# Layer-1 form 0 by load from the fifth pair, layer-2 Relu and sums in one, six GpSimd chunks in the eighth

### What does this kernel compute?

```python
B, M, D = (512, 32, 16)
LAYERS = [64, 64, 64]
x0 = embeddings            # rows gathered from 32 tables by ids, (B, M, D)
xk = x0
outs = []
for W in (W0, W1, W2):
    xk = relu(einsum('bmd,bhd,mhk->bkd', x0, xk, W))
    outs.append(sum(xk, axis=2))
z = concatenate(outs, axis=1)                # (B, 192)
h = concatenate([z, dense_ctx], axis=1)
h = maximum(h @ W_top1 + b_top1, 0.0)
h = maximum(h @ W_top2 + b_top2, 0.0)
y = h @ W_top3
```

### Which lines change?

For the pairs 4 to 7 (the fifth to the eighth) form 0 of layer 1 is no longer made by TensorE's select, but by a DMA load from x_sb and two ScalarE copies; one buffer, xj0_form, now serves all such loads in turn. The Relu of layer 2 of pairs 0 to 5 and its sums over D become one step, an accumulating Relu from PSUM for each sample, and TensorE's next use of result[2] waits for it. The sums of layer 0 for pairs 0 and 1, and of layer 1 for pair 0, move from VectorE to ScalarE; those of layer 0 for the later pairs are done in two halves, ahead of and behind the form copies and loads. The load of layer 2's form 1 is issued ahead of the Relu of the pair before. GpSimd makes 6 chunks of stage (1,7) instead of 4, VectorE 10 instead of 12.

```diff
--- before.py
+++ after.py
@@ -52,15 +52,17 @@
 
 LAYERS = [_stage for _stage in STAGES if _stage[0] > 0]
 LAYERS.remove((2, 0))
-SELECTED = [_stage for _stage in LAYERS if _stage[0] == 1 and _stage[1] < NP - 1]
+SELECTED = [_stage for _stage in LAYERS if _stage[0] == 1 and _stage[1] < 4]
 BY_LOAD = [_stage for _stage in LAYERS if _stage not in SELECTED]
 
 HALVES = 3
 
+SUMMED = NP - 3
+
 
 def pool_chunks(n, p):
 
-    few = {(1, 0): 0, (1, 1): 0, (2, 0): 0, (2, 5): 4, (2, 6): 6, (2, 7): 6, (2, 8): 4}
+    few = {(1, 0): 0, (1, 1): 0, (2, 0): 0, (2, 5): 4, (1, 7): 6, (2, 6): 6, (2, 7): 6, (2, 8): 4}
     return few.get((n, p), 4 if n == 1 else 2)
 
 
@@ -180,8 +182,6 @@
         hidden2 = from_spare(N2 * EARLY_COLUMNS).rearrange("p (k c) -> p k c", k=N2)
         late1 = from_spare(N1 * LATE).rearrange("p (k c) -> p k c", k=N1)
         late2 = from_spare(N2 * LATE).rearrange("p (k c) -> p k c", k=N2)
-
-        xj0_last = z_square
         y_sb = h_form[0:1, 0].rearrange("o (t b) -> o t b", t=2)
 
 
@@ -204,7 +204,6 @@
         index_ready = sem("index_ready")
         rows_gathered = [[sem(f"rows_gathered_p{p}_t{t}") for t in range(2)] for p in range(NP)]
         xj0_loaded = [sem(f"xj0_loaded_t{t}") for t in range(2)]
-        xj0_last_loaded = [sem(f"xj0_last_loaded_t{t}") for t in range(2)]
         left0_copied = sem("left0_copied")
         x0_stored = [[sem(f"x0_stored_p{p}_t{t}") for t in range(2)] for p in range(NP)]
         x0_repeated = [[sem(f"x0_repeated_p{p}_t{t}") for t in range(2)] for p in range(NP)]
@@ -428,20 +427,36 @@
                         elif (n + 1, p - 1) in SELECTED:
                             act.wait_ge(selected, SELECTED.index((n + 1, p - 1)) + 1)
                         for t in range(2):
-                            if n == 1 and p > 1:
-                                act.wait_ge(xj0_loaded[t], 16 * (p - 1))
+                            if (n + 1, p - 1) in BY_LOAD:
+                                act.wait_ge(xj0_loaded[t], 16 * (BY_LOAD.index((n + 1, p - 1)) + 1))
                             act.wait_ge(xj1_loaded[n][t], 16 * p)
                 nc.scalar.activation(x_sb[n][:, 0:columns(p)], result_of(n, p)[:, 0:columns(p)], ACT.Relu
                                      ).then_inc(x_ready[n], 1)
 
-            def sum_d(n, p, copied):
+            def sum_d(n, p, first, end):
 
                 act.wait_ge(x_ready[n], p + 1)
+                if p > 2:
+                    act.wait_ge(x_summed[2], p - 2)
+                for b in range(first, end):
+                    rows = slice(D * b, D * b + D)
+                    done = nc.scalar.activation(x_sb[2][:, rows], x_sb[n][:, rows], ACT.Copy,
+                                                accum_out=d_sums[:, n, START[p] + b:START[p] + b + 1])
+                if end == SAMPLES[p]:
+                    done.then_inc(x_summed[n], 1)
+
+            def relu_x3(p):
+
+                act.wait_ge(z_vector_used, vector_after((2, p)))
+                if p > 0:
+                    act.wait_ge(x_summed[2], p)
+                act.wait_ge(x_summed[0], p + 3)
+                act.wait_ge(x_summed[1], 1)
                 for b in range(SAMPLES[p]):
                     rows = slice(D * b, D * b + D)
-                    done = nc.scalar.activation(copied[:, rows], x_sb[n][:, rows], ACT.Copy,
-                                                accum_out=d_sums[:, n, START[p] + b:START[p] + b + 1])
-                done.then_inc(x_summed[n], 1)
+                    done = nc.scalar.activation(x_sb[2][:, rows], result[2][:, rows], ACT.Relu,
+                                                accum_out=d_sums[:, 2, START[p] + b:START[p] + b + 1])
+                done.then_inc(x_summed[2], 1)
 
             def load_xj1(n, p):
 
@@ -460,27 +475,22 @@
             def load_xj0(n, p):
 
                 act.wait_ge(x_ready[n - 1], p + 1)
-                if n == 1:
-                    act.wait_ge(z_square_used, NP)
-                elif p > 1:
-                    act.wait_ge(left0_copied, 2 * BY_LOAD.index((2, p - 1)) + 2)
+                load = BY_LOAD.index((n, p))
+                if load > 0:
+                    act.wait_ge(left0_copied, 2 * load)
                 for t in range(2):
                     rows = x_sb[n - 1][K * t:K * t + H, 0:columns(p)]
-                    home, loaded = (xj0_form, xj0_loaded) if n == 2 else (xj0_last, xj0_last_loaded)
-                    act.dma_start(home[:, t, 0:columns(p)], rows.unsqueeze(1).broadcast_to([H, DELTAS, columns(p)])
-                                  ).then_inc(loaded[t], 16)
+                    act.dma_start(xj0_form[:, t, 0:columns(p)],
+                                  rows.unsqueeze(1).broadcast_to([H, DELTAS, columns(p)])
+                                  ).then_inc(xj0_loaded[t], 16)
 
             def copy_xj0(n, p):
                 before = LAYERS[LAYERS.index((n, p)) - 1]
                 for t in range(2):
-                    if n == 2:
-                        act.wait_ge(xj0_loaded[t], 16 * p)
-                    else:
-                        act.wait_ge(xj0_last_loaded[t], 16)
+                    act.wait_ge(xj0_loaded[t], 16 * (BY_LOAD.index((n, p)) + 1))
 
                     act.wait_ge(z_vector_ready, 2 * VECTOR_AT[(*before, 1)] + 1 + t)
-                    home = xj0_form if n == 2 else xj0_last
-                    nc.scalar.activation(left[:, 0, t, 0:columns(p)], home[:, t, 0:columns(p)], ACT.Copy
+                    nc.scalar.activation(left[:, 0, t, 0:columns(p)], xj0_form[:, t, 0:columns(p)], ACT.Copy
                                          ).then_inc(left0_copied, 1)
 
             def top_block(n, t, pairs, ready):
@@ -528,34 +538,40 @@
             for p in range(NP - 1):
                 if p < 2:
                     copy_xj1(1, p)
-                if p > 1:
+                    sum_d(0, p, 0, SAMPLES[p])
+                else:
                     copy_xj0(2, p - 1)
                 copy_h(p + 1)
                 relu(1, p)
-                if p > 0:
+                if p == 0:
+                    sum_d(1, 0, 0, SAMPLES[0])
+                elif (1, p + 1) in SELECTED:
                     load_xj0(2, p)
                 if p > 0:
                     copy_xj1(2, p - 1)
                 relu(0, p + 1)
-                if p + 1 == NP - 1:
+                if (1, p + 1) in BY_LOAD:
                     load_xj0(1, p + 1)
                 load_xj1(1, p + 1)
-                if p + 1 == NP - 1:
+
+                if 2 <= p + 1 < NP - 1:
+                    sum_d(0, p + 1, 0, SAMPLES[p + 1] // 2)
+                if (1, p + 1) in BY_LOAD:
                     copy_xj0(1, p + 1)
-                if p > 1:
-                    sum_d(2, p - 2, x_sb[2])
-                if p == 1:
-                    load_xj1(2, p)
+                if p in (1, NP - 2):
+                    copy_xj1(1, p + 1)
+                if (1, p + 1) in BY_LOAD:
+                    load_xj0(2, p)
+                load_xj1(2, p)
+                if 2 <= p + 1 < NP - 1:
+                    sum_d(0, p + 1, SAMPLES[p + 1] // 2, SAMPLES[p + 1])
+                if 1 < p < NP - 2:
+                    copy_xj1(1, p + 1)
                 if p > 0:
-                    copy_xj1(1, p + 1)
-                    if p + 1 < NP - 1:
-                        if p > 1:
-                            act.wait_ge(x_summed[2], p - 1)
-                        sum_d(0, p + 1, x_sb[2])
-                        act.wait_ge(x_summed[0], p + 2)
-                    relu(2, p - 1)
-                if p != 1:
-                    load_xj1(2, p)
+                    if p - 1 < SUMMED:
+                        relu_x3(p - 1)
+                    else:
+                        relu(2, p - 1)
 
             last = NP - 1
             copy_xj0(2, last - 1)
@@ -601,7 +617,7 @@
         @block.vector
         def _(dve):
             def sum_d(n, p):
-                dve.wait_ge(x_ready[n], p + 1)
+                dve.wait_ge(x_ready[n], p + 1 if n < 2 else p - SUMMED + 1)
                 nc.vector.tensor_reduce(d_sums[:, n, START[p]:START[p + 1]],
                                         x_sb[n][:, 0:columns(p)].rearrange("p (b d) -> p b d", d=D),
                                         AXIS.X, ALU.add).then_inc(x_summed[n], 1)
@@ -660,13 +676,10 @@
             for p in range(NP):
                 for k in range(len(vector_units(1, p))):
                     products(1, p, k)
-                    if k == 1:
-                        if p < 2 or p == NP - 1:
-                            sum_d(0, p)
-                        if p == 1:
-                            sum_d(1, 0)
-                        if p == NP - 1:
-                            sum_d(2, p - 2)
+                    if k == 1 and p == NP - 1:
+                        sum_d(0, p)
+                    if k == 2 and p == NP - 1:
+                        sum_d(2, p - 2)
                 if p + 1 < NP:
                     products(0, p + 1, 0)
```

(7 more changed lines are left out.)

### What does the profiler show before the change?

How to read it: one execution, slowest core, us unless ns; L and a number is a source line. 1 busy time by engine, 2 the same in 40 slices (tenths; PEclk the granted TensorE clock), 3 DMA queues, 4 the chain that set the end, 5 groups by cost and what they waited for, 6 DMA issues and landing times.

```text
span 326.8 us, 4693 instructions
## 1 busy us (share of the span) xinstructions
PE 295.5 (90%) x1468; PEld 110.5 (34%) x1468; DVE 267.2 (82%) x120; ACT 143.5 (44%) x860; POOL 243.9 (75%) x161
## 2 busy tenths in 40 slices
PE   0098787986999999999999999999999999999996
PEld 0054342331334333333333333333333334333444
DVE  0037799989999999999999999999999887980402
ACT  1001210328338626672587258725971395212102
POOL 5777777779979888897889788979881995948000
PEclk9999999999999999999999999999999999999999
DMA  6295977979665958399829772987185503300000
GB/s 207 35 271 100 354 179 214 384 180 348 258 129 118 393 186 177 33 346 374 161 46 335 285 126 66 307 325 142 28 264 224 135 26 70 84 12 2 0 0 0
DMA packets 55089, 56.57 MB, mean 173 GB/s; under 512 B 37927, under 2 KB 43849, under 8 KB 51865
## 3 DMA queue, kind: packets, MB, share of 16 engines
q1 hardware_dynamic: 42088, 40.87, 38.3%
q10 hardware_dynamic: 8880, 14.36, 17.3%
q0 software_dynamic: 4096, 1.06, 3.0%
HBM read 41.46 MB, written 2.10 MB: 133 GB/s over the span
## 4 chain that ended last, share of the span: by engine, by line
PE 72%; DVE 10%; POOL 6%; issue 5%; DMA 4%; ACTq 1%; ACT 1%; SPq 0%; DVEq 0%; POOLq 0%
PE result L702 65%; DVE z_vector L634 7%; POOL gathered_rows L352 6%; DVE z_vector L642 2%; DMA r_forms<-x_rows 2%; PE left L752 2%; ACTq L456 1%; PE result L776 1%; PE y_psum L776 1%; PE result L782 1%; PE y_psum L782 1%; DMA x_rows<-gathered_rows 1%; DMA gathered_rows<-table,row_index 1%; DMA ids_all<-ids 1%; PE left L838 1%
## 5 line engine op out<-in xcount | busy, mean ns | idle before, releaser
L702 PE MATMUL result<-z_vector,w_sb 128*64 128x512 f32 (+2 forms) x1072 | 211.2, 542 | 10.2 <-DVE z_vector L642 5.0
L634 DVE TENSOR_TENSOR z_vector<-left,r_forms 128x4096 f32<-128x4096 f32 (+3 forms) x44 | 168.5, 3877 | 4.2 <-PE result L702 2.0
L352 POOL DMA_INDIRECT gathered_rows<-table,row_index x128 | 121.4, 948 | 37.5 <-issue 36.2
L368 POOL TENSOR_TENSOR z_pool<-r_forms,xj_forms 128x2048 f32<-128x2048 f32 (+1 forms) x28 | 121.9, 4377 | 17.3 <-DMA xj_forms<-x_sb 11.7
L702 PEld LDWEIGHTS result<-z_vector,w_sb 128*64 128x64 f32 x1072 | 74.8, 137 | 141.7 <-issue 115.6
L642 DVE TENSOR_TENSOR z_vector<-left,r_forms 128x2048 f32<-128x2048 f32 (+4 forms) x51 | 86.9, 1765 | 22.3 <-DMA r_forms<-x_rows 18.7
L442 ACT ACTIVATE x_sb<-x_sb 128x16 f32<-128x16 f32 x360 | 71.5, 200 | 6.4 <-issue 6.4
L442 ACT ACTIVATION_READ_ACCUMULATOR x_sb<-x_sb 128x1 f32 x360 | 67.3, 187 | 0.0
L702 PE MATMUL result<-z_pool,w_sb 128*64 128x512 f32 (+1 forms) x224 | 48.6, 574 | 0.0
L434 ACT ACTIVATE x_sb<-result 128x512 f32<-128x512 f32 (+2 forms) x27 | 14.9, 551 | 62.9 <-PE result L702 62.7
L416 ACT ACTIVATE left<-xj_forms 128x512 f32<-128x512 f32 (+2 forms) x36 | 18.6, 545 | 29.3 <-DMA xj_forms<-x_sb 13.2
(11 more groups left out here) (42 smaller groups left out, 46.8 us busy)
## 6 DMA issues: line engine op xcount, KB each, us to landing
r_forms<-x_rows SPq DMA_DIRECT2D x24, 1024.0 KB, 7.3
r_forms<-x_rows SPq DMA_DIRECT2D x8, 768.0 KB, 6.7
xj_forms<-x_sb ACTq DMA_DIRECT2D x24, 256.0 KB, 4.3
h_form<-x_rows SPq DMA_DIRECT2D x12, 256.0 KB, 5.2
xj_form<-x_sb ACTq DMA_DIRECT2D x12, 256.0 KB, 4.0
gathered_rows<-table,row_index POOLq DMA_INDIRECT x128, 3.3
r_forms<-x_rows SPq DMA_DIRECT2D x4, 512.0 KB, 6.0
x_rows<-gathered_rows SPq DMA_DIRECT2D x24, 64.0 KB, 2.8
```

What stands on the lines that cost most here:

```text
L352: nc.gpsimd.indirect_dma_start(gathered_rows[:, half % GATHERED, g], None, table, bass.IndirectOffsetOnAxis(ap=row_index[:, at:at + 1], ax ...
L368: nc.gpsimd.tensor_tensor(z_pool[:, unit % NZP, :, :, 0:columns(p)], r_forms(q, p)[:, :, s0:s1], xj1_forms[form_buffer(n, p)][:, :, 0:colu ...
L634: nc.vector.tensor_tensor(z_vector[:, unit % NV, :, 0:s1 - s0, 0:columns(p)], left[:, bank, :, 0:columns(p)].unsqueeze(2).broadcast_to([12 ...
L702: done = nc.tensor.matmul(result_of(n, p)[K * t:K * t + K, 0:columns(p)], weights, z[:, t, 0:columns(p)], start=first, stop=last)
```

### How long did it take before?

| what | value |
|---|---|
| time, median of 3 runs | 330.25 us (329.07 to 330.86) |
| the profiled execution's time | 328.57 us |
| its span | 326.8 us |
| granted TensorE clock | 1.00 in every stretch |
| PE / DVE / ACT / POOL busy | 295.5 / 267.2 / 143.5 / 243.9 us |

### Faster or slower?

Run time stayed within half a per cent, up by 0.41%.

| kernel | median | lowest to highest | ratio to before |
|---|---|---|---|
| before | 330.25 us | 328.48 to 331.56 (27 runs) | |
| changed | 331.60 us | 328.75 to 333.31 (27 runs) | 1.0041 (95% interval 1.0021 to 1.0061) |

The change made the kernel slower, by 0.2 to 0.6%. The profiled execution of the changed kernel took 331.53 us (span 329.7), near its median; that of before took 328.57 us (span 326.8), near its fastest. So the two traces lie 2.9 us apart and the medians only 1.35 us: the traces are used to find places, the ratios to size them. Medians and ratios are of fast runs alone; only the kernel with the first sums back on VectorE had slow ones, two of twelve (334.60 and 335.14 us), and they are left out of its median and ratio.

What follows compares the result with a forecast made beforehand. TensorE and VectorE were both taken as full mid-kernel, VectorE as the path early on. Gains of 1.06 and 0.87 us (together 1.9), less 0.3 to 0.8 of waits, gave about 1.4 off 330.25: 328.8 us, range 326.6 to 331.6.

Steps and rivals of the forecast that it cites:

- That ScalarE's order stood against the gain: Middle periods: ScalarE's longer ordered run makes VectorE wait for h, 0.1 to 0.4 us in each of four, 0.3 to 0.8 in all.
- with two more load issues: ScalarE, from the Relu at 158.49: with two more issues and copies, merged step ends near 179.5, first h copy near 181.4.
- 6.4 us for 32: ScalarE's merged Relu and sums of layer 2: 0.20 us a sample, 6.4 us for 32 samples.
- the rival of 0.25 us a sample: Accumulating Relu reading PSUM takes 0.25 us, not 0.20; four to five periods wait 1.2 us more; near 334 us; no own chance.
- That a later VectorE gives part of the wait back: Four middle periods: a later VectorE gives ScalarE part of each 0.1 to 0.4 us wait back, leaving 0.3 to 0.8 in all.
- They secure that gain and add none: Eighth pair: two chunks moved to GpSimd take some 2.2 us off VectorE, securing the last select's gain and adding none.
- 1.06 us for the last select, nothing for the others: TensorE: the select at 228.36 gives 1.06 us off the end; the first three, where VectorE is full, give nothing.
- 0.87 us for the early sums: Early, where VectorE is the path: two of its three sums, at 53.11, go to an idle ScalarE, 0.87 us off.

### Why was the prediction wrong?

The forecast was 1.4 us faster (328.8 us from 330.25); the kernel became slower, 331.60 us, a ratio of 1.0041 (1.0021 to 1.0061). That is the upper end of the range of 326.6 to 331.6 us.

**The main cause.** VectorE, which is busy all of the time in the middle of the kernel, has to wait for ScalarE's copy of h, because the run of work that ScalarE does in order from layer 0's Relu to that copy has become too long: 22.9 to 23.5 us, where VectorE was ready for h 22.7 us behind the Relu in the first of these periods and the copy itself takes 0.8 us. Two things that the change put into this run make it so together: the new loads with their copies, and the merged Relu and sums. In the changed kernel's trace VectorE waits 1.56, 1.67 and 3.59 us for h, where it had never waited. With the merged step moved behind the copies of h, and nothing else changed, the ratio to before is 0.9957 instead of 1.0041 (328.73 us) and all three waits for h are gone. With the new loads taken out, the selects back and the merged step left in its place the ratio is 0.9976 (329.43 us), and the waits of 1.56 and 1.67 us are gone too.

**That ScalarE's order stood against the gain: right, but mis-sized.** The forecast named this very run and counted 0.3 to 0.8 us of waits in all, 0.1 to 0.4 in each of four periods (four times that is 0.4 to 1.6; the rest was to be given back). The trace has 6.8 us of waits in three periods. They do not reach the end in full: 1.65 us more in one period (34.89 us instead of 33.24), and, behind 212 us, a way to the top network that takes 71.58 us (212.26 to 283.84) instead of 70.77 (210.11 to 280.88) although a select of 1.06 us is gone from it, so about 1.9 us: some 3.5 us together. Most of the 3.59 us is not in this cost: with the bytes of the new loads cut VectorE still waited 3.50 us there, and the kernel was faster than before.

**The step that failed: "with two more load issues".** With them the forecast let the merged step start near 173 us, when TensorE ends layer 2: 14.6 us behind the Relu at 158.49. By its own prices, that needs the eight issues of the run at about 0.6 us each, 4.8 us. They took 7.2 to 7.8 us, and the merged step started 17.3 us behind the Relu in the first of the four periods. In the kernel before, a pair of these issues in the middle periods took 1.21 to 1.24 us, with 4 us and more to the next pair. In the changed kernel eight loads of 256 KB are issued within 12.4 us, in two bursts of four; the first two of a burst still take 1.21 us in seven bursts of eight, the last two 1.6 to 3.3 us. With the new loads, two in each period, cut to 1/32 of their bytes and every instruction kept, the last two issues of the first burst took 1.21 us again and those of the second 1.98, the run shrank from 23.35 to 21.3 us, the waits of 1.56 and 1.67 us went, and the ratio was 0.9946 (328.02 us). The Trainium skill, page "DMA: Bandwidth & Descriptors", section "Issuing engines are not separate DMA queues", says that the time on the sequencer to initiate a DMA "is usually small relative to the DMA itself". The trace does not agree for such a burst: a single issue took up to 2.02 us, where a load of this kind landed 4.0 to 4.3 us after its issue in the kernel before. It fits the same section's statement that DMAs started by different engines run on the same DMA engines: SyncE's issue of a period's first r form, 0.53 to 0.56 us before, took 1.48 to 3.00 us behind the second burst.

A sign was in the trace of the kernel before. Where it issued two such loads of 256 KB and two of 192 KB in a row they took 3.79 us, the first two 1.21 of it, and one pair late in the kernel took 1.67:

```profile
68.46 3.79 ACTq L456 DMA_DIRECT2D xj_forms<-x_sb  x4
240.81 1.67 ACTq L456 DMA_DIRECT2D xj_forms<-x_sb  x2
```

**"6.4 us for 32" and the rival of 0.25 us a sample: both wrong, to the good.** The accumulating Relu out of PSUM took 4.99 us for 32 samples, 0.156 us each. So the merged step started 2.7 us late, was 1.4 us shorter than counted, and the form copies behind it 0.3 us shorter: the copy of h started 1.0 us later than forecast, and that is what turned small waits into whole ones. That the error stayed this small is luck: two wrong prices went against each other. The strongest rival, which foresaw 334 us, had the right direction and place, and the wrong mechanism.

**That a later VectorE gives part of the wait back: right, in another form.** The waits did not settle at a small value in each period; a period with 1.56 us was followed by one with none, then by one with 1.67. The trace shows why. The Relu that starts the run came 33.24 us after the one before it, not yet delayed, while VectorE wanted h 34.8 us after the last time; the next Relu came 34.89 us later and carried the delay, and so VectorE waited again. The size of a wait hangs on issue times that differ from execution to execution: the last two issues of the second burst took 3.21, 1.63, 3.33 and 2.86 us in this trace, and 2.46, 1.98, 2.08 and 1.93 in that of the kernel with four chunks back, whose waits in the first three periods were 0.79, none and 0.34 us. This fits the wider spread of the changed kernel's 27 runs, 4.6 us (328.75 to 333.31) against 3.1 us of the 27 before.

**"They secure that gain and add none" (the six GpSimd chunks): right on the time.** With four chunks again the ratio is 1.0040, the same. But they secured nothing either: VectorE, 2.2 us less loaded there, waited 2.3 us longer for h.

**1.06 us for the last select, nothing for the others: borne out by the traces.** Without selects, and with the merged step moved, the middle periods take 33.24 us, the same as with them. From the same point to the top network it takes 69.90 us (210.45 to 280.35) in that kernel and 70.76 (210.66 to 281.42) in the one with the selects put back, so the last select was worth 0.9 us. The times agree but are less sharp: 0.43% (1.4 us) and 0.24% (0.8 us) faster than before. Where those 0.8 us come from is open, since their way to the top network is that of before.

**0.87 us for the early sums: not seen.** In the changed kernel's trace VectorE does not get ahead: its r form lands 0.4 us later, and then it waits 0.74 us for a select. TensorE, with ScalarE's Relu late behind a later landing of h, had idled 2.35 us and then ran at a granted clock of 0.62 and 0.53 from 40 to 44 us, most of it at the lower level, 1.2 GHz. Single runs of the kernel before also show a mean clock of 0.995, so such a dip is not the change's alone. The VectorE unit that stood behind the sums starts at 53.89 us before; in the five traces with the sums on ScalarE it starts between 53.44 and 54.8 us, so the time at which it can start differs by more than the 0.87 us. With the sums back on VectorE the ratio was 1.0055 (1.0022 to 1.0087), which does not tell it from 1.0041, and the time was no better without the dip. So neither a gain nor a loss of them is shown.

### What carries over to other kernels?

Before work is added to an engine that serves others in order, add up its whole run from the event that starts it to the copy that somebody waits for, and set that against the time at which it is wanted; ScalarE was only 44% busy before the change, but here a run of 21.3 us cost nothing and one of 23.35 us a wait. Price DMA issues by the burst that the new order makes, and look for such a burst in the old trace, not by the pairs of the old order: here the issues of 256 KB loads stopped being cheap when earlier ones were still moving. And put a long step whose result nobody wants soon behind the short one that the bound engine waits for: that alone was worth 0.8% here.

### What did the runs show of the hardware that was not expected?

- Issue time grows with what is in flight. Four loads of 256 KB issued in a row by ScalarE: 1.21 us for the first two (2.28 once), 1.63 to 3.33 us for the last two. With two of the four loads narrow and the same number of instructions the last two took 1.20 to 1.21 us again. The kernel before shows it too: in its burst at 68.46 us the first two took 1.21 us, the last two 1.28 and 0.81. SyncE's issue of the first r form in the same stretch grew from 0.56 us to as much as 3.00.
- An accumulating activation of 128x16 was issued every 0.156 us when it read PSUM and every 0.20 us when it read SBUF, both writing SBUF; the timeline of the changed kernel has both:

```profile
130.05 0.20 ACT L443 ACTIVATE x_sb<-x_sb 128x16 f32<-128x16 f32 x1
...
130.25 0.20 ACT L443 ACTIVATE x_sb<-x_sb 128x16 f32<-128x16 f32 x1
...
143.23 0.17 ACT L457 ACTIVATE x_sb<-result 128x16 f32<-128x16 f32 x1
...
143.39 0.17 ACT L457 ACTIVATE x_sb<-result 128x16 f32<-128x16 f32 x1
```

  The Trainium skill, page "Advanced Engine Details and Errata", section "The Read-Write Bubble", says that ScalarE is closer to PSUM and VectorE closer to SBUF; this trace agrees, with 0.156 against 0.20 us, though the two also differ in the function, Relu and Copy, which no run separates. Toward the end of such a row of 32 the recorded durations rise to 0.37 us while the starts stay 0.156 us apart, so the group's mean of 249 ns is not the time that one takes.
